# An attention and expert layer: the normaliser's product and sum moved from GpSimd to VectorE, with another order of prologue and post-processing

### What does this kernel compute?

```python
def attn(hidden_states, Wq, bq, Wk, bk, Wv, bv, Wo):     # b=4, s=1024, HID=512, H=16, KVH=4, D=128
    q, k, v = (hidden_states @ W.T + bias for each)       # k and v have 4 heads, repeated to 16
    sq, sk = elu(q) + 1, elu(k) + 1
    kv = jnp.einsum('bhsd,bhse->bhde', sk, v)
    qkv = jnp.einsum('bhsd,bhde->bhse', sq, kv)
    norm = jnp.einsum('bhsd,bhd->bhs', sq, sk.sum(axis=2))
    attn = qkv / (norm[..., None] + EPS)
    return attn.transpose(0, 2, 1, 3).reshape(b, s, H * D) @ Wo.T
def ffn(x):                                               # 32 experts of 256, 4 of them per token
    topk_idx, topk_w = route_tokens(sigmoid(x @ gate_w.T), bias_corr)   # capacity 256 rows an expert
    routed = sum over the 4 of w * relu2(x @ up_w[e].T) @ down_w[e].T
    return routed + relu2(x @ shared_up_w.T) @ shared_down_w.T          # shared: 1024 hidden
x = x + layernorm(attn(layernorm(x)))
x = x + layernorm(ffn(layernorm(x)))
```

### Which lines change?

Each step's normaliser was a GpSimd product of queries and key sum over 512 columns and a VectorE sum of it; it becomes four VectorE operations over 128 columns each, which multiply and accumulate at once. The residual addition of the post-processing goes from VectorE to GpSimd, and the post-processing of a chunk is laid into other steps, in halves. In the prologue the query biases are spread by matmuls with selected rows of the identity instead of through DRAM, the biases are added after the projection's other matmuls, tiles are normalised one further ahead, and the key-value products run one tile later. ScalarE splits Wq earlier in a step. In the last phase the last chunk's down projections run tile by tile after all its up projections, with a buffer for each hidden block, and each tile is finished as it is closed. In the diff, lines of "..." stand for the rest: declarations, counts of semaphores and the loads that follow the new order.

```diff
@@ -321,15 +320,6 @@
                     at = 2 * (G + w) + row
                     sp.dma_start(b_raw[at:at + 1, :], d[name]).then_inc(in_const, 16)
             sp.dma_start(wv_raw, d["wv"]).then_inc(in_wv, 16)
-            sp.wait_ge(a_set, 1)
-            sp.dma_start(bq_store[:, :], bq_turned).then_inc(st_bq, 16)
-            sp.wait_ge(st_bq, 16)
-            for g in range(G):
-                for row in range(2):
-                    at = 2 * g + row
-                    sp.dma_start(b_raw[at:at + 1, :].rearrange("a (j n) -> a j n", j=HPG),
-                                 bq_store[g * HPG:(g + 1) * HPG, :].rearrange("(a j) n -> a j n", a=1)
-                                 ).then_inc(in_const, 16)
...
@@ -437,14 +430,11 @@
                 pool.tensor_tensor(wo[:, k % 2, 1, :], raw[:, k % 2, :], wo[:, k % 2, 0, :].bitcast(F32),
                                    ALU.subtract).then_inc(p_wo, 1)
 
-            def products(s):
-                b = s // (2 * G * TPC)
-                pool.wait_ge(d_sq, s + 1)
-                pool.wait_ge(a_ks, b + 1)
-                g = s // TPC % G
-                pool.tensor_tensor(tokens(q_exp[:, :]), tokens(sq[:, s % 2, :]),
-                                   ksum[:, b % 2, g * D:(g + 1) * D].rearrange("p (a d) -> p a d", a=1).to_broadcast(
-                                       [P, HPG, D]), ALU.mult).then_inc(p_prod, 1)
+            def residual(e, tiles):
+                for t in tiles:
+                    pool.wait_ge(in_res[t % 2], 16 * (2 * e + t // 2 + 1))
+                    pool.wait_ge(d_y, TPC * e + t + 1)
+                    pool.tensor_tensor(acc[:, t, :], acc[:, t, :], x_res[:, t % 2, :], ALU.add).then_inc(p_mid, 1)
 
...
@@ -459,8 +449,9 @@
             def prep(m):
                 if m == 0:
                     reciprocal_deviation(0)
-                if m + 1 < TPB:
-                    reciprocal_deviation(m + 1)
+                    reciprocal_deviation(1)
+                if m + 2 <= TPB:
+                    reciprocal_deviation(m + 2)
                 keys_low(m)
                 if 1 <= m <= KC:
                     wq_low(m - 1)
...
-                if live(s):
-                    products(s)
+                if e1 is not None and (g, t) in ((1, 0), (1, 1)):
+                    residual(e1, (2 * t, 2 * t + 1))
...
@@ -613,10 +604,10 @@
                     act.wait_ge(in_wv, 16)
                     act.activation(wv_h[:, :, :], wv_raw, ACT.Copy).then_inc(a_set, 1)
                 keys(m, q_ps)
+                if m + 1 < TPB:
+                    turned(m + 1)
                 keys_high(m)
                 values(m, tr_ps)
-                if m + 1 < TPB:
-                    turned(m + 1)
                 if 1 <= m <= KC:
                     wq_high(m - 1)
                 if m == TPB - 1:
...
@@ -634,6 +625,9 @@
                     state_high(n, 3, ka_ps)
                 if live(s):
                     queries(s)
+                if n < G - 1 and t >= 1:
+                    for i in ([KC * (n + 1) + t - 1] if t < 3 else [KC * (n + 1) + 2, KC * (n + 1) + 3]):
+                        wq_high(i)
                 if makes(n):
                     load_wo(made(n) * HPG + t + 3)
...
@@ -743,9 +734,16 @@
                                          op0=ALU.min, op1=ALU.add).then_inc(d_sq, 1)
 
             def normal(s):
-                dve.wait_ge(p_prod, s + 1)
+                b, g = s // (2 * G * TPC), s // TPC % G
+                dve.wait_ge(d_sq, s + 1)
+                dve.wait_ge(a_ks, b + 1)
                 dve.wait_ge(d_sqn, s)
-                dve.tensor_reduce(norm[:, :], tokens(q_exp[:, :]), AX.X, ALU.add).then_inc(d_rn, 1)
+                for j in range(HPG):
+                    at = slice(j * D, (j + 1) * D)
+                    last = dve.scalar_tensor_tensor(out=q_exp[:, at], in0=sq[:, s % 2, at], scalar=1.0,
+                                                    in1=ksum[:, b % 2, g * D:(g + 1) * D], op0=ALU.mult,
+                                                    op1=ALU.mult, accum_out=norm[:, j:j + 1])
+                last.then_inc(d_rn, 1)
...
                     dve.wait_ge(in_const, CONST)
                     dve.wait_ge(p_set, 3)
+                    dve.wait_ge(t_bq, 2)
+                    dve.tensor_tensor(b_raw[0:2 * G, :], b_raw[0:2 * G, :], kb_ps[0:2 * G, :], ALU.add).then_inc(d_bias, 1)
+                    dve.wait_ge(d_bias, 1)
                     dve.tensor_copy(b_high, b_raw).then_inc(d_set, 1)
-                    dve.wait_ge(d_set, 6)
+                    dve.wait_ge(d_set, 7)
                     dve.tensor_tensor(b_low, b_raw, b_high.bitcast(F32), ALU.subtract).then_inc(d_set, 1)
                     dve.tensor_scalar(b_part, b_high.bitcast(F32), even_row[:, :], None, ALU.mult).then_inc(d_bias, 1)
-                    dve.wait_ge(d_set, 7)
-                    dve.wait_ge(d_bias, 1)
+                    dve.wait_ge(d_set, 8)
+                    dve.wait_ge(d_bias, 2)
                     dve.scalar_tensor_tensor(out=brow[:, :], in0=b_low, scalar=odd_row[:, :], in1=b_part,
                                              op0=ALU.mult, op1=ALU.add).then_inc(d_set, 1)
                     dve.wait_ge(a_set, 3)
                     dve.tensor_tensor(wv_l[:, :, :], wv_raw, wv_h[:, :, :].bitcast(F32),
                                       ALU.subtract).then_inc(d_set, 1)
-                if m + 1 < TPB:
-                    normed(m + 1)
-                    scaled(m + 1)
+                    normed(1)
+                    scaled(1)
                 keys(m)
-                values_low(m, tr_ps)
                 if m + 1 < TPB:
                     turned_low(m + 1)
+                if m + 2 <= TPB:
+                    normed(m + 2)
+                    scaled(m + 2)
+                values_low(m, tr_ps)
                 sum_keys(m)
-                state(m)
+                if m > 0:
+                    state(m - 1)
                 if m == TPB - 1:
-                    group_state(0)
+                    state(m)
 
             def statistics(e, tiles, st_, steps, mv_read):
                 for t in tiles:
...
-            def residual(e, tiles):
-                for t in tiles:
-                    dve.wait_ge(in_res[t % 2], 16 * (2 * e + t // 2 + 1))
-                    dve.wait_ge(d_y, TPC * e + t + 1)
-                    dve.tensor_tensor(acc[:, t, :], acc[:, t, :], x_res[:, t % 2, :], ALU.add).then_inc(d_mid, 1)
-
-            def normal_residual(e):
...
@@ -961,9 +962,8 @@
             def slot(c, g, t):
                 n, m = c * G + g, key_tile(c, g)
                 s, e1, e2 = TPC * n + t, post(c, 1), post(c, 2)
-                if m is not None and t == 0:
-                    normed(m)
-                    scaled(m)
+                if t == 0 and makes(n):
+                    group_state(n)
                 if m is not None and t == 2:
...
@@ -973,22 +973,24 @@
                 if m is not None and t == 3:
                     values_low(m, ka_ps)
                 if e1 is not None:
-                    if (g, t) == (0, 0):
+                    if (g, t) == (0, 1):
                         statistics(e1, (0, 1), stats1, d_stat1, d_y)
                     if (g, t) == (0, 2):
                         statistics(e1, (2, 3), stats1, d_stat1, d_y)
                         aggregate(e1, stats1, mv1, d_stat1)
                     if (g, t) == (0, 3):
-                        normal_output(e1)
+                        normal_output(e1, (0, 1))
                     if (g, t) == (1, 0):
-                        residual(e1, (0, 1))
+                        normal_output(e1, (2, 3))
+                    if (g, t) == (1, 1):
                         statistics(e1, (0, 1), stats2, d_stat2, d_norm)
-                    if (g, t) == (1, 1):
-                        residual(e1, (2, 3))
+                    if (g, t) == (1, 2):
                         statistics(e1, (2, 3), stats2, d_stat2, d_norm)
                         aggregate(e1, stats2, mv2, d_stat2)
-                    if (g, t) == (1, 2):
-                        normal_residual(e1)
+                    if (g, t) == (1, 3):
+                        normal_residual(e1, (0, 1))
+                    if (g, t) == (2, 0):
+                        normal_residual(e1, (2, 3))
                 if e2 is not None and (g, t) == (0, 1):
                     slots_and_weights(e2)
...
@@ -1011,8 +1013,9 @@
                     queries_low(s - 1)
                 if m is not None and t == 0:
                     turned_low(m)
-                if t == 3 and makes(n + 1):
-                    group_state(n + 1)
+                if m is not None and t == 1 and m + 1 < NT:
+                    normed(m + 1)
+                    scaled(m + 1)
...
@@ -1024,17 +1027,18 @@
                     last = pe.transpose(blocks(ka_ps)[:, b, :], xn[:, b * P:(b + 1) * P], ident[:, :])
                 last.then_inc(t_xt, 1)
 
```

(94 more changed lines are left out.)

33 lines of the change are left out of this document (16 added, 17 removed).

### What did one profiled run look like?

One profiled execution on the slowest core, in us unless ns is written; L12 is line 12 of the kernel. 1 busy time (PEld: TensorE's weight loads), 2 busy tenths in 40 slices (PEclk: granted clock), 3 DMA queues, 4 the chain that ended last, 5 costly groups with the idle time before them and its releaser, 6 DMA issues. The chain is left out here.

```text
span 1999.0 us, 26943 instructions
## 1 busy us (share of the span) xinstructions
PE 1773.2 (89%) x8617; PEld 1464.0 (73%) x8617; DVE 1240.3 (62%) x2482; ACT 681.6 (34%) x1192; POOL 815.2 (41%) x649
## 2 busy tenths in 40 slices
PE   5889999998999998999998988932999969999996
PEld 4667778876877876877876866722899848888875
DVE  4455556576576576677475475542888846666666
ACT  2233332232432232332232322200555534333331
POOL 1244322144334135325236334134777734444542
PEclk9989999999999999999998999965999979999998
DMA  4438785455565444555444464213899861222222
GB/s 162 147 137 299 290 341 178 149 203 192 175 235 185 168 151 168 203 210 198 161 160 172 174 228 136 94 55 116 289 314 323 273 228 43 93 86 78 67 71 81
DMA packets 137952, 351.70 MB, mean 176 GB/s; under 512 B 26462, under 2 KB 37614, under 8 KB 126328
## 3 DMA queue, kind: packets, MB, share of 16 engines
q1 hardware_dynamic: 99736, 305.42, 43.6%
q10 hardware_dynamic: 17632, 33.04, 4.6%
q0 software_dynamic: 20480, 11.94, 2.1%
HBM read 254.53 MB, written 151.00 MB: 203 GB/s over the span
## 5 line engine op out<-in xcount | busy, mean ns | idle before, releaser
L445 POOL TENSOR_TENSOR a_q_exp<-a_sq,a_ksum 128x512 f32<-128x512 f32 x128 | 164.9, 1288 | 528.2 <-DVE a_sq L742 528.1
L66 PE MATMUL a_out_ps<-a_mo,a_st 128*128 128x512 f32 x512 | 215.5, 421 | 30.9 <-DVE a_st L760 30.9
L66 PE MATMUL a_q_ps<-a_wq,a_xq 128*128 128x512 f32 x512 | 203.9, 398 | 12.9 <-POOL a_wq L430 10.1
L67 PE MATMUL a_out_ps<-a_mo,a_st 128*128 128x512 f32 x512 | 208.7, 408 | 0.0
L68 PE MATMUL a_out_ps<-a_mo,a_st 128*128 128x512 f32 x512 | 208.7, 408 | 0.0
L68 PE MATMUL a_q_ps<-a_wq,a_xq 128*128 128x512 f32 x512 | 203.2, 397 | 0.0
L67 PE MATMUL a_q_ps<-a_wq,a_xq 128*128 128x512 f32 x512 | 202.9, 396 | 0.0
L1576 POOL DMA_INDIRECT s_got<-expert_rows,s_slot x128 | 148.9, 1164 | 116.0 <-DVE s_slot L1735 59.4
L742 DVE SCALAR_TENSOR_TENSOR a_sq<-a_q_exp,a_sq 128x512 f32<-128x512 f32 x128 | 88.2, 689 | 152.6 <-ACT a_sq L577 152.6
L575 ACT ACTIVATE a_q_exp<-a_q_ps 128x512 f32<-128x512 f32 x128 | 76.6, 599 | 291.8 <-PE a_q_ps L68 270.5
L748 DVE TENSOR_REDUCE a_norm<-a_q_exp 128x4 f32<-128x512 f32 x128 | 87.5, 684 | 139.9 <-POOL a_q_exp L445 139.9
(11 more groups left out here) (236 smaller groups left out, 4566.4 us busy)
## 6 DMA issues: line engine op xcount, KB each, us to landing
a_wq<-wq_split SPq DMA_DIRECT2D x56, 1024.0 KB, 6.9
kv_wo_split<-a_mo SPq DMA_DIRECT2D x16, 1536.0 KB, 5.8
a_mo<-kv_wo_split SPq DMA_DIRECT2D x16, 1536.0 KB, 8.4
x_turned_split<-a_xt SPq DMA_DIRECT2D x32, 512.0 KB, 3.0
a_xq<-x_turned_split SPq DMA_DIRECT2D x32, 512.0 KB, 5.5
slot_rows<-a_x_res SPq DMA_DIRECT2D x8, 2048.0 KB, 14.6
e_x_in<-slot_rows SPq DMA_DIRECT2D x32, 512.0 KB, 5.8
e_up<-in_up SPq DMA_DIRECT2D x32, 512.0 KB, 5.9
```

What stands on the lines that cost most here:

```text
L66: pe.matmul(out, lhs[0], rhs[0], start=first, stop=False, skip_group_check=True)
L67: pe.matmul(out, lhs[0], rhs[1], start=False, stop=False, skip_group_check=True)
L445: pool.tensor_tensor(tokens(q_exp[:, :]), tokens(sq[:, s % 2, :]), ksum[:, b % 2, g * D:(g + 1) * D].rearrange("p (a d) -> p a d", a=1).to ...
```

### How long did it take before?

| what | value |
|---|---|
| time, median of 3 runs | 1999.92 us (1993.39 to 2003.58) |
| profiled execution, its own time | 2000.83 us |
| its span | 1999.0 us |
| TensorE busy | 1773.2 us, 89% |
| VectorE busy | 1240.3 us, 62% |
| GpSimd busy | 815.2 us, 41% |
| ScalarE busy | 681.6 us, 34% |
| mean granted TensorE clock | 0.948 of full speed |

### What happened to the run time?

The edit saved 1.1% of the run time.

The changed kernel takes 1974.11 us, the median of four runs (1966.7 to 1975.68), against 1996.66 us of four runs of the kernel before: a ratio of 0.9885 with a 95% interval of 0.9861 to 0.991. The profiled span fell from 1999.0 to 1972.7 us. VectorE's busy time rose to 1310.9 us, GpSimd's fell to 682.0 us.

The account below looks back on a forecast made before the run. The prediction took TensorE to set the time, with only its idle time to be won. Its terms, 11 + 8 + 2 + 5 + 9 + 6, sum to 41 us, of which it kept 38: 1962 us, range 1938 to 1986 us.

Parts of the forecast that it names:

- the chain from queries to turned queries: Attention steps: four VectorE multiplications, 1.2 us, shorten it by about 0.6 us a step; 11 of TensorE's 30.9 us waits go.
- The mean idle of 1.12 us a step: Attention steps: VectorE's average idle for GpSimd's product, 132.1 us in 118 steps, which the new normaliser replaces.
- The way to the slower side: Attention steps: accumulating operations cost 0.6 us each, adding about 0.4 us on most steps: 2020 us; slower 0.05.
- Split Wq: Attention steps: GpSimd without products and ScalarE's earlier splitting remove most of TensorE's 10.1 us wait: 8 us.
- Split state: Attention steps: TensorE's waits of 21.1 us lie in a chain whose order hardly changes: 2 us.
- The prologue: Before attention: biases no longer delay key projection, 5 of 11.0 us; later key-value products and earlier normalisation, 9 of 12.0.
- The end: Last phase: some 7 instead of 17 us behind the last matmul, about 4 us given back: 6 us.
- relief for VectorE: Attention steps: VectorE's busy time grows by 0.5 us a step, less the residual additions that go to GpSimd.

### Why was the prediction right in sign and wrong in its terms?

The prediction was 1962 us (1938 to 1986), a gain of 38 us; the changed kernel took 1974.11 us, 1.15% less than the kernel before. The sign held, and between 22 and 26 us came of the 38 (the medians differ by 22.6, the profiled spans by 26.3). The time lies inside the range, and that is in part luck: in the sum behind it one term was far too small, three groups were too large, one was about right, and a loss was missing, and these errors partly offset each other.

**The main cause** is the new normaliser: GpSimd's product goes to VectorE, where four operations multiply and accumulate at once. Put alone into the kernel before, it took 1971.41 us, ratio 0.9881 (0.9848 to 0.9913), as much as the whole change; the whole change with the old normaliser took 1992.35 us, ratio 0.998 (0.996 to 0.9999). The rest of the change moves time about: it nets 0.2% with the old normaliser, at the edge of the interval, and nothing that the runs resolve on top of the new one.

**How the normaliser pays.** The prediction argued that the chain from queries to turned queries becomes 0.6 us shorter in each step, and took 11 of the 30.9 us off that TensorE waits for its end. The chain from positive to normalised queries became 0.98 us shorter (3.57 to 2.59 us, median), these waits fell by 23.7 us, to 7.2, and the attention's steps by 24.4 us (by 27.7 with the normaliser alone). The four operations and their reads together take 0.94 us (median), where the prediction estimated 1.2. The size was missed by half, and the step that failed is the one that let a shorter chain be the whole mechanism, and idle time of TensorE all that can be won:

- The shorter chain isn't worth anything everywhere. Of the 27.7 us, 0.5 lie in the first of the eight chunks and -1.2 in the last eight steps of the others; 28.4 lie in the first eight of the sixteen steps of chunks 2 to 8, in which VectorE post-processes the chunk before and GpSimd, from chunk 3 on, issues the sixteen scatters of the one before that. Nearly half, 13.2 us, lies in the eight steps of chunk 8 alone, which went from 65.0 to 51.8 us: TensorE's idle time there fell from 9.9 to 1.1 us and its granted clock rose from 0.948 to 1.000. No keys of later tiles are made there, and TensorE has 240 matmuls in these steps against 324 to 348 in chunks 3 to 6. That it has less to do while it waits is a likely reason why the chain tells most there, but no run tried it.
- Idle time isn't all that was won. With the normaliser alone TensorE's idle time in the steps fell by 15.6 us; the other 12.1 us are busy time, as the same 5282 matmuls ran at a granted clock of 0.972 instead of 0.966. The sum had no term for this.
- GpSimd works in one fixed row, and a product behind scatters comes late. The kernel before shows it in its timeline (start us, us, instruction [idle before, releaser]):

```profile
1056.20 0.68 DVE L742 SCALAR_TENSOR_TENSOR a_sq<-a_q_exp,a_sq 128x512 f32<-128x512 f32 x1
1056.25 1.47 POOL L455 DMA_INDIRECT slot_rows<-a_x_norm,a_slot_of  x1 [0.30 <-issue]
1058.02 0.97 POOL L455 DMA_INDIRECT slot_rows<-a_x_norm,a_slot_of  x1 [0.30 <-issue]
1059.30 0.98 POOL L455 DMA_INDIRECT slot_rows<-a_x_norm,a_slot_of  x1 [0.30 <-issue]
1060.29 1.30 POOL L445 TENSOR_TENSOR a_q_exp<-a_sq,a_ksum 128x512 f32<-128x512 f32 x1
1061.62 0.69 DVE L748 TENSOR_REDUCE a_norm<-a_q_exp 128x4 f32<-128x512 f32 x1 [4.75 <-POOL a_q_exp L445]
...
1063.69 0.68 DVE L760 TENSOR_TENSOR a_st<-a_tr_ps,a_st 128x512 fp32r<-128x512 f32 x1
1064.43 0.80 PE L66 MATMUL a_out_ps<-a_mo,a_st 128*128 128x512 f32 x1 [3.66 <-DVE a_st L760]
```

  The queries end at 1056.9 us, the product starts at 1060.3, behind three scatters; VectorE idles 4.75 us and TensorE 3.66. In most steps the product starts 0.08 us after the queries, in the third to sixth step of chunks 3 to 8, among the scatters, on average 0.3 to 1.9 us. The mean idle of 1.12 us a step on which the prediction built hid that.
- The product and its wait also cost by standing in GpSimd's row, as what stands behind them comes later, the scatters too. With the normaliser on VectorE and only a wait for the queries left in GpSimd's row, one column of work behind it, the kernel took 1985.62 us, ratio 0.9953 (0.9932 to 0.9975): 14.8 of the 27.7 us of the steps were lost although the chain stayed at 2.61 us. Of these, 6.3 lie in one step: its chunk's last scatter was issued 3.0 us later, landed amid other DMA traffic 7.0 us behind its issue instead of 0.9, and VectorE's next write of the scattered rows waited 5.57 us for it. The step took 13.0 us instead of 6.6, at a granted clock of 0.74 instead of 1.00; in the kernel before it took 12.8. With an unused product of 512 columns there, all of it was lost (1998.52 us, ratio 1.0008, 0.999 to 1.0026); with the same product waiting for the normalised queries, the chain was the shortest of all, 2.12 us, and the time 2019.02 us, with 18.1 us of TensorE's waits ending 0.1 us behind a split of Wo that stood behind the product in GpSimd's row.
- The accumulating form counts too. With product and sum as two operations on VectorE, and GpSimd free, the kernel took 1983.26 us, ratio 0.9933 (0.9907 to 0.9958), about half of the gain. That kernel and the one with the unused product have the same chain (3.06 and 3.04 us) and differ by 13.3 us in the steps: that is what the unused product costs in GpSimd's row, with what it may take from other VectorE operations.

So the shorter chain and the freed row of GpSimd carry the gain together. Their shares don't add up: the chain shortened by half a microsecond brought nothing while the unused product held the row (steps 1201.6 us against 1201.5), 13.2 us with the row free, and the next half microsecond, by the accumulating form, another 14.5. No run has the old chain and a free row, so the row alone has no price here.

**The way to the slower side** wanted 0.6 us for each accumulating operation. They took 345 ns, and 81 ns for each accumulator's read, partly at the same time; VectorE's busy time rose by 70.6 us over the whole span, and the steps still became 24.4 us shorter.

**Split Wq, 8 us expected, nothing came.** The prediction let ScalarE's earlier splitting and a freer GpSimd take most of 10.1 us of waits off. They stand at 9.8 us, and those for the stored halves of Wq rose from 2.7 to 9.4. With the normaliser alone, GpSimd free of the product, they stand at 10.7. The split was moved earlier in ScalarE's order, but it now waits there for its data: from 100 to 240 us ScalarE waits for the load,

```profile
ACT a_wq L536 <- DMA a_raw<-in_wq: 10.1, 3, 4.2
```

where it waited 0.2 us before.

**Split state, 2 us expected:** the waits for it rose from 21.1 to 33.7 us. 8.6 us of that are another wait of the same matmuls, without a named releaser, which fell from 10.5 to 1.9; together they rose by 4.0 us. That TensorE came sooner to the same chain, and that part of what the other waits lost is found here, fits this but isn't shown by a run.

**The prologue, 5 + 9 us expected, 1 to 3 came.** The waits for the bias rows (11.0 us) and the values' low halves (12.0) did go, and the first key matmul starts at 12.33 us instead of 18.66. But the first query matmul starts at 100.7 us against 104.1, and six other profiles with the old prologue show 100.7 to 103.2 there, two others with the new one 101.0 and 101.9. The two waits were counted as time won, though other waits stood close behind them: for the normalised input 7.5 us (3.2 before), for the low half of Wk 3.6, for the key-value products 3.3, for the turned input 2.8. So idle time fell by 7.8 us, and of these 4.4 came back as busy time of TensorE, with eight more matmuls and a granted clock of 0.937 there instead of 0.967. Part of the new waits may come from VectorE's normalisation: seven of nine tiles take 1.48 to 1.51 us here, while GpSimd splits keys, where every tile took 0.55 in the kernel before; no run tried that by itself.

```profile
75.94 1.48 DVE L681 TENSOR_SCALAR a_xn<-a_x_in,a_mv,a_rstd 128x512 f32<-128x512 f32 x1 [0.67 <-POOL a_rstd L413]
```

**The end, 6 us expected, 4.9 came.** The tail behind the last matmul fell by 10.3 us, from 16.8 to 6.5, as expected; the crowded last phase gave 5.4 back, where 4 were set aside, 3.3 of them as idle time of TensorE with new waits for VectorE's and ScalarE's halves of the hidden blocks. In the kernel before, the new last phase alone gained 3.4 us in these stretches (1995.83 us, ratio 0.9985, 0.9961 to 1.0009: inconclusive as a time). Mechanism and size were about right.

**What the sum left out** is the drain between attention and experts, +5.7 us. The prediction saw the residual additions only as relief for VectorE. With the last chunk there are no steps left to hide them: four additions on GpSimd, two pairs of 2.49 us, stand in one row with the scatters on which the experts wait. With those four alone back on VectorE the drain took 82.0 us instead of 87.2 (1969.15 us in all, ratio 0.987, 0.9834 to 0.9906).

### What carries over to other kernels?

When work leaves an engine with a fixed order, price what stands behind it in that row, and not only the wait at its consumer; a wait that is put into such a row costs even with next to no work behind it (14.8 us here), and with the same product more when its releaser came later (20.2 us here). Read a mean wait position by position before it is spread over all steps: here nearly all of the gain lay in less than half of them, and nearly half of it in eight of 128. Look at what a late DMA issue meets: 3 us of delay put a scatter among other transfers, and it landed 7.0 us behind its issue instead of 0.9. And before a wait of TensorE is booked as gain, look for the wait that ends next, or for the load behind an operation that is to start earlier.

### What did the runs show of the hardware?

A VectorE operation with two inputs took much longer beside a GpSimd product: 0.69 us instead of 0.29 for 128x128, in a step of the kernel with an unused product in GpSimd's row, two operations of 256 columns that took 1.55 us. With GpSimd's product moved behind them the same operations took 288 ns on average, against 429 beside it. The Trainium skill ("SBUF — State Buffer", Who interferes with whom) says that a VectorE instruction with two SBUF inputs and a GpSimd instruction that reads SBUF contend for one pair of ports, which the one that came first holds for its whole instruction. The trace agrees: of VectorE's four operations in that step, the first and the third took 0.29 and 0.28 us, and the second and the fourth lasted 0.69 us and ended 0.15 us behind GpSimd's two. So work taken off GpSimd can also make VectorE's operations shorter; the prediction took 292 ns from undisturbed rows for each of the four, and in the changed kernel they took 345.

An accumulating operation shows as two instructions in the trace: 480 of 345 ns and 480 reads of 81 ns. The Trainium skill ("VectorE: DVE Perf Modes", Two Vector instructions with no wait between them) says that an operation that also writes out its accumulator is two instructions, and the trace agrees.

Issuing a scatter from GpSimd took 0.97 to 1.50 us in its row in the steps, with 0.3 us between two; sixteen in a chunk fill some 22 us in the kernel before, and other work of that row comes late among them.
